# Gates of the mixture layers: exponential from tanh, one pass for two norms, own tokens uncopied, Selector moved

## The edit

A method `take_table` issues a one-element activation of a given function at the start of a stage. The gates' exponential becomes a tanh of half the argument, followed by three DVE instructions that compute (1 + tanh) / (1 - tanh). In `GeluMoe` ACT's order has the tanh behind the GELUs of expert 0. In `SwigluMoe` `NormPair` computes the statistics once and both inverse roots in one POOL instruction of twice the width; PE turns the second norm in the middle of `up(0)`, ACT does `turn2` ahead of the first SiLU, and DVE's `hidden(0)` stands behind the start of the softmax. `OwnFirst` writes into `m.x` directly. `Selector` stands behind the second `GeluMoe`.

```diff
@@ -108,9 +108,10 @@
         self.w2 = sb("w2", [P, 1024])
         self.stats = sb("stats", [P, TB, 6])
         self.mv = sb("mv", [P, TB, 2])
-        self.var = sb("var", [P, TB])
-        self.rstd = sb("rstd", [P, TB])
-        self.mhalf = sb("mhalf", [P, TB])
+        self.var = sb("var", [P, 2 * TB])
+        self.rstd = sb("rstd", [P, 2 * TB])
+        self.mhalf = sb("mhalf", [P, 2 * TB])
+        self.warm = sb("warm", [P, 1])
         self.small = sb("small", [P, 64])
         self.gates = [sb(f"gate{i}", [P, 64]) for i in range(4)]
         self.arena = sb("arena", [P, ARENA])
@@ -160,6 +161,10 @@
         for _ in range(n):
             pe.matmul(bank[:, :], self.idle[:, 0:P], self.idle[:, :], start=True, stop=True)
 
+    def take_table(self, act, function):
+
+        act.activation(self.warm[:, :], self.mhalf[:, 0:1], function)
+
     def mat(self, name):
         return self.mats[:, MATS.index(name), :]
 
@@ -217,6 +222,50 @@
         m, nt = self.m, self.tiles
         eng.wait_ge(m.ln_var, self.n + 1)
         eng.tensor_tensor(m.rstd[:, 0:nt], m.var[:, 0:nt], m.mhalf[:, 0:nt], ALU.pow).then_inc(m.ln_rstd, 1)
+
+
+class NormPair:
+
+
+    def __init__(self, m, src, dst, dst2, tiles):
+        self.m, self.src, self.dst, self.dst2, self.tiles = m, src, dst, dst2, tiles
+        self.n, self.first = m.n_ln, m.n_norm
+        halves = tiles // HALF
+        self.other = namedtuple("Other", "first tiles dst")(self.first + halves, tiles, dst2)
+        m.n_ln += 1
+        m.n_norm += 2 * halves
+
+    def dve_first(self, eng, ch):
+        m, nt = self.m, self.tiles
+        for t in range(nt):
+            last = eng.bn_stats(m.stats[:, t, :], self.src[:, t, :])
+        ch.link(last)
+        for t in range(nt):
+            last = eng.bn_aggr(m.mv[:, t, :], m.stats[:, t, :])
+        ch.link(last)
+        eng.tensor_scalar(m.var[:, nt:2 * nt], m.mv[:, 0:nt, 1], 1 + LN_EPS, LN_EPS * LN_EPS, ALU.mult, ALU.add)
+        eng.tensor_scalar(m.var[:, 0:nt], m.mv[:, 0:nt, 1], 1.0, LN_EPS, ALU.mult, ALU.add).then_inc(m.ln_var, 1)
+
+        eng.wait_ge(m.ln_rstd, self.n + 1)
+        self.scale(eng, self.dst, 0)
+        eng.wait_ge(m.ln_norm, self.first + nt // HALF)
+
+    def dve_other(self, eng):
+        self.scale(eng, self.dst2, self.tiles)
+        eng.wait_ge(self.m.ln_norm, self.first + 2 * (self.tiles // HALF))
+
+    def scale(self, eng, dst, at):
+        m = self.m
+        for t in range(self.tiles):
+            last = eng.tensor_scalar(dst[:, t, :], self.src[:, t, :], m.mv[:, t, 0:1], m.rstd[:, at + t:at + t + 1],
+                                     ALU.subtract, ALU.mult)
+            if t % HALF == HALF - 1:
+                last.then_inc(m.ln_norm, 1)
+
+    def pool(self, eng):
+        m, n = self.m, 2 * self.tiles
+        eng.wait_ge(m.ln_var, self.n + 1)
+        eng.tensor_tensor(m.rstd[:, 0:n], m.var[:, 0:n], m.mhalf[:, 0:n], ALU.pow).then_inc(m.ln_rstd, 1)
 
 
 class Turn:
@@ -388,9 +437,14 @@
 
 
 def softmax_out(eng, ch, m, nt):
+
     sm, rc = m.small[:, 16:16 + nt], m.small[:, 32:32 + nt]
     e3 = m.gates[1][:, 0:nt * NE].rearrange("p (t e) -> p t e", e=NE)
     p3 = m.gates[2][:, 0:nt * NE].rearrange("p (t e) -> p t e", e=NE)
+    tanh, upper = m.gates[1][:, 0:nt * NE], m.gates[2][:, 0:nt * NE]
+    ch.link(eng.tensor_scalar(upper, tanh, -1.0, 1.0, ALU.mult, ALU.add))
+    ch.link(eng.reciprocal(upper, upper))
+    ch.link(eng.scalar_tensor_tensor(out=tanh, in0=tanh, scalar=1.0, in1=upper, op0=ALU.add, op1=ALU.mult))
     ch.link(eng.tensor_reduce(sm, e3, AX.X, ALU.add))
     ch.link(eng.reciprocal(rc, sm))
     ch.link(eng.tensor_tensor(p3, e3, rc.unsqueeze(2).to_broadcast([P, nt, NE]), ALU.mult))
@@ -599,6 +653,7 @@
 
     def act(self, eng):
         m, s = self.m, self.s
+        m.take_table(eng, ACT.Gelu)
         order = self.order()[:self.FIRST]
         early = self.FIRST if self.call else 1
         for e, i in order[:early]:
@@ -606,8 +661,6 @@
         self.turn.act(eng)
         for e, i in order[early:]:
             self.high(eng, e, i)
-        eng.wait_ge(s.exp_in, 1)
-        eng.activation(m.gates[1][:, 0:TB * NE], m.gates[0][:, 0:TB * NE], ACT.Exp).then_inc(s.exp, 1)
 
         def gelus(e, which):
             ready, done, h, at = [(s.h1_ready, s.gelu1, self.h1, 0), (s.h2_ready, s.gelu2, self.h2, 2)][which]
@@ -627,6 +680,8 @@
                     eng.activation(self.h1h[:, slot, :], h[:, slot, :], ACT.Copy).then_inc(s.h1_high, 1)
 
         gelus(0, 0)
+        eng.wait_ge(s.exp_in, 1)
+        eng.activation(m.gates[1][:, 0:TB * NE], m.gates[0][:, 0:TB * NE], ACT.Tanh, scale=0.5).then_inc(s.exp, 1)
         self.high(eng, 2, 0)
         gelus(1, 0)
         for e in range(NE):
@@ -653,10 +708,9 @@
             (TB * NE * NE,), (S,))
         self.wh, self.wl, xh, xl = m.carve((NE + 1, 2 * HID), (NE + 1, 2 * HID), (S,), (S,), of=m.parts)
         self.xh, self.xl = xh[:, 0:self.n], xl[:, 0:self.n]
-        self.norm = Norm(m, m.x, m.xn, tiles)
+        self.norm = NormPair(m, m.x, m.xn, m.xn2, tiles)
         self.turn = Turn(m, self.norm, [(m.xt[:, :], None, None), (xh, None, None)])
-        self.norm2 = Norm(m, m.x, m.xn2, tiles, twice=True)
-        self.turn2 = Turn(m, self.norm2, [(self.xa, "l3_s", "l3_b")])
+        self.turn2 = Turn(m, self.norm.other, [(self.xa, "l3_s", "l3_b")])
 
     def sync(self, eng):
         m, s = self.m, self.s
@@ -683,7 +737,6 @@
 
     def pool(self, eng):
         self.norm.pool(eng)
-        self.norm2.pool(eng)
 
     def split_weights(self, eng, e):
 
@@ -698,11 +751,11 @@
 
     def dve(self, eng, ch):
         m, s, nt = self.m, self.s, self.tiles
-        self.norm.dve(eng, ch)
+        self.norm.dve_first(eng, ch)
         self.split_weights(eng, 0)
         self.turn.wait(eng)
         eng.tensor_tensor(self.xl, m.xt[:, 0:self.n], self.xh.bitcast(F32), ALU.subtract).then_inc(s.x_split, 1)
-        self.norm2.dve(eng, ch)
+        self.norm.dve_other(eng)
         self.split_weights(eng, 1)
 
         def hidden(e):
@@ -713,8 +766,6 @@
                 eng.wait_ge(s.silu, 2 * e + j + 1)
                 eng.tensor_tensor(self.h[:, e % 2 * 2 + j, 0:self.n], self.sg[:, j, 0:self.n],
                                   m.bank[2 + j][:, 0:self.n], ALU.mult).then_inc(s.h_ready, 1)
-
-        hidden(0)
 
         eng.wait_ge(s.const, 32)
         eng.wait_ge(s.logits, 1)
@@ -722,6 +773,7 @@
         z3 = z.rearrange("p (t e) -> p t e", e=NE)
         ch.link(eng.tensor_copy(z, m.bank[4][:, 0:nt * NE]))
         softmax_in(eng, ch, m, z3, nt, s.exp_in)
+        hidden(0)
         eng.wait_ge(s.exp, 1)
         p3 = softmax_out(eng, ch, m, nt)
         rank = m.gates[3][:, 0:nt * NE].rearrange("p (t e) -> p t e", e=NE)
@@ -760,6 +812,8 @@
 
             after(eng, s.h_ready, 2 * e)
             for half, bank in ((0, 0), (1, 2)):
+                if e == 0 and half == 1:
+                    self.turn2.pe(eng)
                 for j in range(2):
                     at = half * HID + j * P
                     last = product(eng, m.bank[bank + j][:, 0:self.n],
@@ -785,7 +839,6 @@
         self.turn.pe(eng, 20 if self.call else ENTERING)
         self.turn.wait(eng)
         up(0)
-        self.turn2.pe(eng)
         eng.wait_ge(s.const, 32)
         self.turn2.wait(eng)
         for t in range(nt):
@@ -806,12 +859,13 @@
                 after(eng, s.h_ready, 2 * (e - 1) + j + 1)
                 eng.activation(self.sg[:, j, 0:self.n], m.bank[j][:, 0:self.n], ACT.Silu).then_inc(s.silu, 1)
 
+        m.take_table(eng, ACT.Silu)
         self.turn.act(eng)
+        self.turn2.act(eng)
         silus(0)
-        self.turn2.act(eng)
         eng.wait_ge(s.exp_in, 1)
         z = slice(0, self.tiles * NE)
-        eng.activation(m.gates[1][:, z], m.gates[0][:, z], ACT.Exp).then_inc(s.exp, 1)
+        eng.activation(m.gates[1][:, z], m.gates[0][:, z], ACT.Tanh, scale=0.5).then_inc(s.exp, 1)
         for e in range(1, NE + 1):
             silus(e)
 
@@ -2510,9 +2564,8 @@
         first, second = m.own[:, 0:1], m.own[:, 1:2]
         eng.tensor_scalar(front, a, first, None, ALU.mult)
         ch.link(eng.tensor_scalar(back, a, second, None, ALU.mult))
-        eng.scalar_tensor_tensor(out=front, in0=b, scalar=second, in1=front, op0=ALU.mult, op1=ALU.add)
-        ch.link(eng.scalar_tensor_tensor(out=back, in0=b, scalar=first, in1=back, op0=ALU.mult, op1=ALU.add))
-        ch.link(eng.tensor_copy(m.x[:, :, :], m.xn[:, :, :]))
+        ch.link(eng.scalar_tensor_tensor(out=a, in0=b, scalar=second, in1=front, op0=ALU.mult, op1=ALU.add))
+        ch.link(eng.scalar_tensor_tensor(out=b, in0=b, scalar=first, in1=back, op0=ALU.mult, op1=ALU.add))
 
     def none(self, eng):
         pass
@@ -2522,7 +2575,7 @@
 
 LAYERS = [
     lambda m: [MixFfn(m, 0), RelativeAttention(m), MixFfn(m, 1)],
-    lambda m: [GeluMoe(m, 0), RotaryAttention(m), Selector(m), GeluMoe(m, 1)],
```

(1 more changed line is left out.)

## What the kernel has to compute

```python
def _L1_ffn_ref(x, ...):                       # called twice
    gate_weights = softmax(x @ gate_w + gate_b)
    topk_vals, topk_idx = top_k(gate_weights, 2)
    h = gelu(einsum('bse,neh->bsnh', x, w1) + b1)
    h = gelu(einsum('bsnh,nhk->bsnk', h, w2) + b2)
    expert_out = einsum('bsnh,nhe->bsne', h, w3) + b3
    return sum of topk_vals * expert_out[topk_idx]
...
def _L3_ffn_ref(x, ...):                       # called twice, 8 experts, top 2
    xn = (xf - mu) * rsqrt(var + LN_EPS) * ln_scale + ln_bias
    probs = softmax(xn @ gate_w.T)
    tk_probs, tk_idx = top_k(probs, 2);  tk_probs /= tk_probs.sum() + EPS
    out = silu(xf @ sWg) * (xf @ sWu) @ sWd
    for e in range(8): out += w[:, e:e+1] * (silu(xf @ Wg[e]) * (xf @ Wu[e]) @ Wd[e])
...
x = x + 0.5 * _L1_ffn_ref(_layernorm(x), ...)
x = x + 0.5 * _L3_ffn_ref(_layernorm(x), ...)
```

## The kernel as it stood

| what | value |
|---|---|
| median of 3 runs | 891.51 us (890.75 to 898.3) |
| profiled execution, own time | 891.22 us |
| its span on the slowest core | 889.3 us (cores 877.9 to 889.3 us) |
| PE busy | 776.5 us, 87% of the span |
| DVE / ACT / POOL busy | 557.1 / 442.2 / 241.8 us |
| table loads of ACT | 14 of 1.28 us each, by line: L807 three, L621, L814, L1294 and L1162 two each, others one each |
| mean granted TensorE clock, per core | 0.908 to 0.922 |

### One profiled run, no edit

How to read it: one execution, slowest core, us unless ns; L and a number is a source line. 1 busy time by engine, 2 the same in 40 slices (tenths; PEclk the granted TensorE clock), 3 DMA queues, 4 the chain that set the end, 5 groups by cost and what they waited for, 6 DMA issues and landing times. The chain is left out here.

```text
span 889.3 us, 13987 instructions; the slowest of 8 cores (877.9 to 889.3 us)
## 1 busy us (share of the span) xinstructions
PE 776.5 (87%) x4693; PEld 548.8 (62%) x4693; DVE 557.1 (63%) x1421; ACT 442.2 (50%) x1031; POOL 241.8 (27%) x289
## 2 busy tenths in 40 slices
PE   4879989885999999987988999787789978987978
PEld 2436656564885356666875775466557747853767
DVE  4456666663546776644447786563768857755954
ACT  2457777423761066636748662422467503216942
POOL 1000000002323644462328860131496400000000
PEclk9765886697999999998999999979799998997999
DMA  4466999604234000010123210300303021110001
GB/s 144 165 213 235 282 317 309 184 1 145 86 105 157 0 1 2 1 53 26 43 55 132 70 56 0 110 1 2 116 18 90 18 72 35 57 29 1 2 2 36
DMA packets 32105, 75.00 MB, mean 84 GB/s; under 512 B 5009, under 2 KB 16289, under 8 KB 29730
## 3 DMA queue, kind: packets, MB, share of 16 engines
q1 hardware_dynamic: 32034, 74.10, 26.5%
HBM read 52.98 MB, written 21.10 MB: 83 GB/s over the span
## 5 line engine op out<-in xcount | busy, mean ns | idle before, releaser
L77 PE MATMUL bank<-parts 128*128 128x512 f32 (+1 forms) x346 | 144.1, 416 | 22.7 <-ACT arena L621 8.8
L1294 ACT ACTIVATE arena<-arena,small 128x512 f32<-128x512 f32 (+3 forms) x160 | 104.6, 655 | 65.6 <-DVE small L1281 65.3
L81 PE MATMUL bank<-parts 128*128 128x512 f32 (+1 forms) x346 | 136.7, 395 | 0.1
L78 PE MATMUL bank<-parts 128*128 128x512 f32 (+1 forms) x346 | 136.2, 394 | 0.0
L219 POOL TENSOR_TENSOR rstd<-var,mhalf 128x4 f32<-128x4 f32 (+1 forms) x15 | 14.5, 969 | 390.5 <-DVE var L205 390.5
L1281 DVE CUSTOM_DVE_ANT_0 arena<-bank,arena 128x512 f32<-128x512 f32 (+3 forms) x128 | 74.5, 584 | 55.3 <-PE bank L1268 43.2
L1326 PE MATMUL bank<-mats,arena 128*128 128x128 f32 x544 | 98.7, 317 | 2.2 <-issue 0.9
L77 PEld LDWEIGHTS bank<-parts 128*128 128x128 f32 x346 | 68.2, 197 | 49.0 <-issue 17.1
L1326 PEld LDWEIGHTS bank<-mats,arena 128*128 128x128 f32 x544 | 66.6, 157 | 39.7 <-issue 28.9
L81 PEld LDWEIGHTS bank<-parts 128*128 128x128 f32 x346 | 68.2, 197 | 15.7 <-DVE parts L488 1.0
L1340 DVE COPY arena<-bank 128x512 f32<-128x512 f32 (+2 forms) x112 | 70.3, 629 | 10.2 <-PE bank L1326 10.1
(11 more groups left out here) (326 smaller groups left out, 1446.0 us busy)
## 6 DMA issues: line engine op xcount, KB each, us to landing
shift<-arena SPq DMA_DIRECT2D x16, 1280.0 KB, 8.6
arena<-shift SPq DMA_DIRECT2D x16, 1024.0 KB, 11.0
arena<-in_l_w SPq DMA_DIRECT2D x68, 192.0 KB, 3.5
arena<-in_l_w SPq DMA_DIRECT2D x16, 514.0 KB, 4.9
arena<-in_l_w SPq DMA_DIRECT2D x9, 384.0 KB, 3.4
arena<-in_l_qk SPq DMA_DIRECT2D x8, 258.0 KB, 2.7
stacks<-in_stacks SPq DMA_DIRECT2D x1, 1280.0 KB
arena<-in_l_w SPq DMA_DIRECT2D x9, 128.0 KB, 2.1
```

The source lines that it names most:

```text
L77: pe.matmul(out, wh, xh, start=start, stop=False)
L78: pe.matmul(out, wl, xh, start=False, stop=False)
L81: return pe.matmul(out, wh, xl, start=False, stop=stop)
L1294: eng.activation(sc, sc, ACT.Exp, scale=-1.0, bias=self.at(self.stats, i), accum_out=self.sum_of(i)).then_inc(s.exp, 1)
```

## Expected

PE was taken to bound the kernel nearly everywhere, idling at the gates. GELU stages 9.8 us gained, first SwiGLU 1.3 lost, second 0.5 gained: 9.0 us, discounted by half a microsecond to 883.0 us, range 878.5 to 888.0.

## Timing with the edit

Run time went down by 0.77%.

Over 21 runs of each, the kernel after the change has a median of 886.07 us (880.26 to 954.52), the kernel before 891.68 us. The ratio of after to before is 0.9923, 95% interval 0.9901 to 0.9945: 6.9 us faster, between 4.9 and 8.8 (0.0077, 0.0055 and 0.0099 of 891.68). This is under 1%.

A forecast was written before the change was run, and what follows sets the result against it.

The forecast's parts named there:

- The rival outcome: All four gates: tanh in neither the GELU nor SiLU table, two loads per gate, about 892 us; no separate chance given.
- largest term: Both GELU stages: 4.5 + 5.3 = 9.8 us gained.
- The gap closes: GELU stages: table taken beforehand and tanh behind the first GELUs end PE's wait, about 4.4 us first call, 3.8 second.
- The clock: Second GELU stage: clock staying up returns 2 to 3 us; DVE's later expert 1 splits take back 1 to 2.
- Both stages together: The two GELU stages: 4.5 + 5.3 = 9.8 us gained.
- The Selector: Ahead of the second GELU stage: inverse root no longer queues on POOL, 1.3 us earlier; fillers leave 0.8 us.
- First SwiGLU stage: Copy saves 0.46 us, wider root and second variance cost 0.8, later hidden(0) about 1 us: 1.3 us lost.
- Second SwiGLU stage: Last SwiGLU stage: with its table load hidden, 0.5 us gained.

## Looking back

### Why the prediction was nearly right, and where it was off

The forecast was 883.0 us, 8.5 us faster; measured is 6.9 us faster, and the sum behind the forecast was 9.0 us. The rival outcome, two table loads at every gate, did not come: the trace has 10 loads where there were 14. Direction and cause were right; its largest term was too large, and part of the closeness is luck, since by the traces the steps make only 4.6 us.

The main cause of the gain: in the two GELU stages ACT no longer holds back the first GELUs, for which PE waits, until the gate's exponential and a table load of 1.28 us are done. PE's idle time ahead of expert 1 fell from 4.39 to 0.69 us in the second stage, on all eight cores, and the stages from 65.3 to 62.2 and from 66.1 to 62.4 us (means of eight cores, before over two traces). With this part alone the median was 887.9 us against 893.3, ratio 0.9958 (0.9921 to 0.9996), and the two stages 3.1 and 3.2 us shorter; with the tanh left ahead of the GELU, and only the table load gone, 890.1 us, ratio 0.998 (0.9938 to 1.0023), and the stages 1.3 and 1.4 us shorter. Most of it is thus the order: of the 3.71 us by which expert 1 starts earlier in the second stage it makes 2.28 us and the load 1.43 us. The tanh is cheap to place there, as it needs no table of its own: the trace has no load at it. The new order with the exponential kept was not run.

Step by step:

- *The gap closes, 4.4 us in the first call and 3.8 in the second.* Right for the second: expert 1 starts 3.71 us earlier behind expert 0. In the first it closes on some cores only: 0 to 2.90 us of idle time are left, 1.69 us on core 7 for 4.40 before, where ACT's first GELU now stands behind copies of weights that waited for their DMA until 211.07 us, while the bank was full at 209.8 us. The prediction left this queue on ACT out.
- *The clock, 2 to 3 us back in the second call, of which DVE's later splits take 1 to 2.* This step failed. Of the clock about 0.9 us came back on core 7: from the first matmul of expert 1 to the third matrix it took 11.00 us at a mean granted clock of 0.73, and now takes 10.11 us and the wait, at 0.86 with the wait in it. But PE waits 2.03 us for the splits of expert 1, and behind this new wait the clock falls again (matmuls take 0.63 us from 404.87 us on, and 0.39 or 0.40 us ahead of that). So the step, booked as a gain, is a loss of 1.1 us. The prediction had DVE's softmax 0.9 us longer; from its start to the splits it is 2.24 us longer, 5.71 for 3.47 us. The three instructions behind the tanh take 1.36 us of it, one of them slowed to 0.72 us beside POOL, and a product that ran beside POOL took 1.40 us for 0.42. For the first call no such wait was booked at all; there it is 0 to 2.58 us by core.
- *Both stages together.* The term was 9.8 us (4.5 and 5.3, the Selector in it) and measured 6.8 (3.1 and 3.7). On core 7 the second adds up to 3.6 us at the third matrix: 3.71 from the gap, 1.03 from the Selector, 0.9 from the clock, less the 2.03 us of the wait. Moving the splits does not take the wait away: with the splits ahead of the softmax PE waited 2.02 us for the gate weights instead, and the stages stayed at 62.5 and 62.1 us. It is the length of DVE's softmax that has become the limit; no run shortened it.
- *The Selector, 0.8 us.* Right in size: the inverse root started 2.90 us behind the statistics and now 1.57, the first product 6.36 and now 5.33 us behind them, so 1.0 us. Without the Selector's move the second stage took 62.9 us against 62.4 with it. The inverse root is 1.33 us earlier; the other 0.3 us goes to the fillers of `keep_busy`, behind which PE had idled 0.80 us ahead of the transposes and now does not idle. The Selector did fit into POOL's idle time behind the second GELU stage: it ran from 440.75 us for 7.04 us, and POOL's next instruction waited for DVE until 451.60 us.
- *First SwiGLU stage, a loss of 1.3 us.* Right in direction: 1.4 us longer and 0.33 saved (0.46 was booked for the copy), 1.1 us lost. The reason was half right. The place of `hidden(0)`, the hidden values of the first expert, was given about 1 us; with it back ahead of the softmax the stage took 56.7 us for 57.0, so it is worth 0.3 us. By the trace the rest is the double-width root (1.64 for 1.01 us) and the three DVE instructions behind the tanh, 0.82 us, which the sum had at nothing; neither was taken away alone.
- *Second SwiGLU stage, 0.5 us gained.* 39.0 us before, 37.9 after, and on core 7 the third matrix of the first expert started 14.27 us behind the statistics and now 13.52 us. But the length of the stage trades with that of the attention ahead of it, and nothing was changed here alone, so the term is not proved.
- *Not foreseen:* the distance attention, which the change doesn't touch, 67.9 us before (two traces) and 70.1 after. The length goes with the granted clock, and the kernel before shows 67.0 to 71.5 us itself, on one core of sixteen 69.8 us or more, where 38 of 48 cores of the changed kernels have that. It may be chance or a shift in when the stage begins; the runs do not tell. With the changes to the SwiGLU stages and the own tokens alone the whole kernel was slower, ratio 1.0051 (1.0008 to 1.0094), which does not add up with the 0.9958 of the GELU part to the 0.9923 of all.

The sum by traces: 6.8 - 1.1 - 2.2 + 1.1 = 4.6 us, where 6.9 us (4.9 to 8.8) were timed. Where the other 2.3 us lie is open. The stages between do not show them: up to the first GELU stage it took 198.9 and 195.7 us in two traces of before and 198.7 after, and from the end of the second GELU stage to the SwiGLU statistics 268.4 and 268.2 us before and 269.1 after, with the copy gone and the Selector at its new place in it, means of eight cores. The first of them differs by 3.2 us between two executions of the same kernel, so single traces cannot settle 2 us of the whole.

### What to carry to other kernels

When a small chain (a gate, a softmax) stands in an engine's program ahead of work that feeds TensorE, move it behind that work and fetch the function's table before the stage; but add up at once how long the chain then is on its next engine, and find the first wait on its result, since the gain ends there. When an experiment moves work ahead of the chain and the wait only moves, as here from 2.03 to 2.02 us, the chain's length is the limit and not its place. A stage whose length differs by 4 us between the cores of one run can't be used as evidence from one trace.

### What the runs showed of the hardware

The length of an unchanged stage goes with the granted clock far more than I had expected: 67.0 us at 0.97, 0.82 and 0.89 in its first three stretches of 16 us, 71.5 us at 0.89, 0.51 and 0.75, on two cores of one execution with the same instructions. One stretch alone does not tell it: a core of the kernel after had 69.9 us at 0.82, 0.82 and 0.72.

DVE slows beside POOL: in the softmax of the second GELU stage the 128x256 product of two SBUF tiles (line 428 of the kernel after) started at 400.48 us and took 1.40 us while POOL subtracted from 400.24 to 401.59 us. The same product of the kernel before took 0.42 us at 410.78 us, with POOL idle. The Trainium skill, "SBUF — State Buffer", "Who interferes with whom", states that a DVE instruction with two SBUF inputs contends with a GpSimd instruction that reads SBUF, for ports that only one of them can hold at a time; the trace agrees, as DVE's instruction ended 0.29 us after POOL's. This is 1.0 us of the chain that PE then waits 2.03 us for.
